# The end of a graph and expert kernel: skipping empty chunks in one branch, three score parts, four sets of diagonals

## The chip, the core and the metric

The kernel runs on one core of a Trainium2 chip. The metric is the device time of one execution, in microseconds, lower is better. The median of three runs before the change is 2325.63 us (2320.2 to 2327.69).

The core has five engines with their own instruction streams, which wait for one another by counters in semaphores: TensorE (PE, matrix products), VectorE (DVE), ScalarE (ACT), GpSimd (POOL; here it issues the indirect DMAs, which gather or scatter rows by a list of indices) and SyncE (SP; here it issues the plain DMAs).

## What is computed

The input is a matrix x of 6250 rows and 256 columns and two lists of edges. First a graph layer adds to x, then a mixture of experts whose gates come from a graph attention. Cut to what matters:

```python
x = x + L0_gnn(layernorm(x))                  # 100000 sorted edges: gather, weigh, sum by destination, tanh
x3 = layernorm(x)                             # input of the second layer
h = (x3 @ W_gat).reshape(M, HEADS, NUM_EXPERTS)
a_src, a_dst = (h * att_src).sum(-1), (h * att_dst).sum(-1)
e = leaky_relu(a_src[src] + a_dst[dst], 0.2)  # 131072 edges and one loop per node
ee = exp(e - segment_max(e, dst)[dst])
alpha = ee / (segment_sum(ee, dst)[dst] + 1e-16)
agg = segment_sum(h[src] * alpha, dst) + b_gat
scores = layernorm(agg).reshape(M, HEADS, NUM_EXPERTS).mean(1)
topk_s, topk_i = top_k(scores, 2); w = softmax(topk_s)
for ei in range(4):
    g = where(topk_i == ei, w, 0).sum(-1)
    out = out + g * (gelu(x3 @ W1[ei] + b1[ei]) @ W2[ei] + b2[ei])
x = x + out
```

## The kernel before

Nodes are tiled by 128: 49 tiles (NT), the last of them with 106 rows. The program is written out by engine; each engine runs its own part in the order in which the code stands, and the semaphores do the rest.

- **Stage one** (to about 1060 us): 782 steps of 128 edges. GpSimd gathers the rows of a step (L649) into a ring of 32, TensorE multiplies them by a selection (L1603), DVE adds into the sums (L1170) and, between the steps, sorts the 131072 edges of the second graph by destination. `segments` counts them and computes where each node's last edge stands. After the sort the edges lie in 128 rows of `gathered` columns, one row per partition; here `gathered` is 784 of at most 1024.
- **Stage two** (to about 2150 us): GpSimd gathers a row of 24 numbers for each edge (L675), 784 gathers of 128 edges. DVE takes them in turns of 32 columns, `chunk(t)`: running maximum and running sums by destination (scans along the row). ScalarE makes two exponentials per turn (L865, L866), SP stores the running sums of a turn to `sums_d` in DRAM (`store_sums`). There are 32 turns in the code (TURNS); each stands behind its own branch on `gathered > t * CH` (`chunk_or_none`), and a turn that is left out adds the counts it would have made. Meanwhile TensorE and ScalarE compute all experts' outputs, which SP stores as `y_d`.
- **Between the partitions**: the last running values of each partition are turned by TensorE into rows (L1685), DVE scans along the 128 partitions (L1351 to L1362), they are turned back, and the one row of `sums_d` in which a destination passes from one partition to the next is read by GpSimd (L682), mended and written back (L684).
- **Scores**: GpSimd gathers for each node the row of `sums_d` at its last edge (L689), 49 gathers of 128 rows. `score(q, n0, n1)` on DVE makes the gates of the tiles n0 to n1, with three waits for ScalarE in it (exponentials, a square root, exponentials); `PARTS` cuts the 49 tiles into 24 and 25.
- **Sum of the experts** by the gates. Even tiles are DVE's (L1463, four multiply-adds a tile). Odd tiles are TensorE's: ScalarE makes four diagonal matrices of a tile's gates (`diagonals`, L891), TensorE adds x and the four products in a PSUM bank (L1697, L1699), ScalarE copies the bank out (`sum_copy`, L896). There are two sets of diagonals and two banks.
- **The ring**: the experts' outputs and x of a tile lie in one of 23 slots (YR); 16 are loaded while stage two ends, seven (in regA) after the mended row, and each of the other 26 after the tile that had its slot has been stored (`load_tile`, `store_out`; `LEAD` says how many stores go ahead of a load).

ScalarE's order at the end is: a part's exponentials and root, then that part's diagonals and copies, then the next part's exponentials. DVE's is score, sums, score, sums.

Of the kernel before, what the change touches and what calls it, by code (L numbers as in the profile page):

```python
# [22 lines left out]
P = 128  # L23
# [5 lines left out]
BIG = 1e30  # L29
# [35 lines left out]
def gnn_moe(nc, x, src, dst, edge_weight, gnn_w, gnn_gamma, gnn_beta, w_gat, att_src, att_dst, b_gat,  # L65
# [112 lines left out]
    with ctx:  # L178
# [137 lines left out]
        lastk = sb("lastk", [P, 1])  # L316
        sidx = sb("sidx", [P, NT], u32)
# [55 lines left out]
        PARTS = ((0, NT // 4 * 2), (NT // 4 * 2, NT))  # L373
# [6 lines left out]
        diag = regE[:, 0:2 * NE * P].rearrange("p (a e c) -> p a e c", a=2, e=NE)  # L380
# [67 lines left out]
        s_esum = [sem("s_esum0"), sem("s_esum1")]  # L448
# [21 lines left out]
        def _(sp):  # L470
# [46 lines left out]

            sp.wait_ge(s_so, SORTED)
# [72 lines left out]
            for t in range(FT - 1, TURNS):  # L591
                store_sums(t, t % 2)
            sp.wait_ge(s_fixed, 16)
            def store_out(k):
                m = P if k < NT - 1 else LAST
                sp.wait_ge(s_cmbp if k % 2 else s_cmb, k // 2 + 1)
# [18 lines left out]
        def _(pool):  # L615
# [39 lines left out]
            pool.wait_ge(s_adz, 16 * 2)  # L655
# [24 lines left out]
            for s in s_lcd:  # L680
                pool.wait_ge(s, 16 * (TURNS // 2 + 1))
# [12 lines left out]
        def _(act):  # L694
# [190 lines left out]
            def diagonals(n):  # L885

                j = n // 2
                if j >= 2:
                    act.wait_ge(s_sum, j - 1)
                for e in range(NE):  # L890
                    ins = act.activation(diag[:, j % 2, e, :], ident[:, :], ACT.Copy, scale=gate(n)[:, e:e + 1])  # L891
                ins.then_inc(s_diag, 1)

            def sum_copy(n):
                act.wait_ge(s_sum, n // 2 + 1)
                act.activation(ring(n % YR)[:, NE, :], bank[2 + n // 2 % 2][:, 0:D], ACT.Copy).then_inc(s_cmbp, 1)  # L896

            for q, (n0, n1) in enumerate(PARTS):
# [3 lines left out]
                act.activation(f4[3][:, hs], f4[3][:, hs], ACT.Exp).then_inc(s_mx, 1)  # L902
                act.wait_ge(s_sqv, q + 1)
                act.activation(t49[:, 0, n0:n1], t49[:, 0, n0:n1], ACT.Sqrt, bias=eps[:, :], scale=1.0).then_inc(s_sqa, 1)
                act.wait_ge(s_ma, 2 * q + 2)
                act.activation(f4[2][:, hs], f4[2][:, hs], ACT.Exp).then_inc(s_mx, 1)
                act.wait_ge(s_gate, q + 1)
# [9 lines left out]
        def _(dve):  # L917
# [201 lines left out]
            def segments():  # L1119
# [14 lines left out]
                v(dve.tensor_copy(runp[:, 0:1], runi[:, :]))  # L1134
                v.mark(dve.tensor_scalar(runp[:, 3:4], runp[:, 0:1], -1.0, float(RUN), ALU.mult, ALU.add))
# [141 lines left out]
            v(dve.memset(last[:, H:W], 0.0))  # L1277
# [66 lines left out]
            v(dve.tensor_scalar(cf[:, 2:3], nfirst[:, :], runp[:, 0:1], None, ALU.is_equal))  # L1344
            v(dve.tensor_tensor(cf[:, 2:3], cf[:, 2:3], keep[:, 0:1], ALU.mult))
            v(dve.tensor_scalar(cf[:, 2:3], cf[:, 2:3], -1.0, BIG, ALU.add, ALU.mult))
            v.mark(dve.tensor_copy(cin[:, 2, :], cf[:, 2:3].to_broadcast([P, LF])))
            dve.tensor_copy(cin[:, 3, :], neg[:, 0:1].to_broadcast([P, LF])).then_inc(s_cin, 1)  # L1348
# [5 lines left out]
            v(dve.tensor_tensor_scan(crow[:, 6, 1:P + 1], crow[:, 2, 0:P], crow[:, 0, 0:P], -BIG, ALU.add, ALU.max))  # L1354
            v(dve.tensor_tensor(crow[:, 4, 0:P], crow[:, 6, 0:P], crow[:, 2, 0:P], ALU.add))
            v.mark(dve.tensor_tensor(crow[:, 4, 0:P], crow[:, 4, 0:P], crow[:, 6, 1:P + 1], ALU.subtract))
            v(dve.tensor_tensor(crow[:, 5, 0:P], crow[:, 0, 0:P], crow[:, 6, 1:P + 1], ALU.subtract))
            dve.sem_inc(s_ce, 1)
            dve.wait_ge(s_cx, 1)
            v(dve.tensor_tensor(crow[:, 1, 0:P], crow[:, 1, 0:P], crow[:, 5, 0:P], ALU.mult))  # L1360
            v(dve.tensor_tensor_scan(crow[:, 7, 1:P + 1], crow[:, 4, 0:P], crow[:, 1, 0:P], 0.0, ALU.mult, ALU.add))
            dve.tensor_tensor(crow[:, 0, 0:P], crow[:, 6, 0:P], crow[:, 3, 0:P], ALU.add).then_inc(s_cb, 1)  # L1362
# [28 lines left out]

            def score(q, n0, n1):
# [79 lines left out]
            for q, (n0, n1) in enumerate(PARTS):  # L1472
                score(q, n0, n1)
                combine(n0, n1)
# [3 lines left out]
        def _(pe):  # L1478
# [212 lines left out]
            for n in range(1, NT, 2):  # L1691
                j, b = n // 2, n % YR
                pe.wait_ge(s_diag, j + 1)
                pe.wait_ge(s_yl[b], loaded(n))
                if j >= 2:
                    pe.wait_ge(s_cmbp, j - 1)
                pe.matmul(bank[2 + j % 2][:, 0:D], ident[:, :], ring(b)[:, NE, :], start=True, stop=False)  # L1697
                for e in range(NE):
                    ins = pe.matmul(bank[2 + j % 2][:, 0:D], diag[:, j % 2, e, :], ring(b)[:, e, :], start=False, stop=e == NE - 1)  # L1699
# [26 lines left out]
```

## Time and profile before

| | |
|---|---|
| median of the runs | 2325.63 us |
| the profiled execution: its own time, its span | 2322.04 us, 2320.2 us |
| busy in the span: PE, DVE, ACT, POOL | 80%, 45%, 45%, 70% |
| the chain that ended last, by engine | POOL 63%, issue 21%, PE 7%, DVE 3%, ACT 3%, DMA 2% |
| indirect DMAs of GpSimd | 782 + 784 + 49 + 49 and three single ones |

The page counts from the start of the span. The chain is followed back from the last instruction: each step names what released the one after it, and "issue" is time in which an engine waited for nothing that the profile shows. The timeline lists the instructions one by one: start, duration, engine, line, and in square brackets the idle time before it with what ended it. PEclk is TensorE's granted clock as a share of full speed.

### The profile page before, as it was taken

To read this page: it belongs to the slowest core of one execution; us is meant where nothing else is said; L and a number is where in the kernel's file an instruction comes from. 1 tells how busy PE (TensorE), PEld (TensorE's weight loads), DVE (VectorE), ACT (ScalarE), POOL (GpSimd) and SP (SyncE) were. 2 spreads that over 40 slices of the span, in tenths; PEclk is the share of its full clock that TensorE was granted. 3 is DMA by queue.
4 is the path that set the end of the run, shared out by engine and by line. 5 is a ranking of instruction groups with operands and counts; after the bars stand their busy time and mean duration, and the time that the engine had idled before them with its cause. 6 is when DMAs were issued, how large, how long until landed. Compare 5 with 4: busy or idle time off the path is not lost.

```text
span 2320.2 us, 32674 instructions
## 1 busy us (share of the span) xinstructions
PE 1861.2 (80%) x8909; PEld 1560.0 (67%) x8909; DVE 1046.8 (45%) x3873; ACT 1036.5 (45%) x3267; POOL 1618.9 (70%) x1683
## 2 busy tenths in 40 slices
PE   1678889888989778778999999999999899860045
PEld 0678779778878777767767777777776676650034
DVE  7666666566565666655600322322231221313266
ACT  8565666767667666304342333333332322320033
POOL 0777777777777777773777777777777777777350
PEclk6555555665555555555589999999999999985567
DMA  9833333333333333344322212222221121226447
GB/s 282 233 103 103 103 103 105 103 103 103 105 103 106 103 103 103 103 119 140 91 47 46 60 38 57 60 49 45 60 56 38 35 60 35 60 44 202 142 125 286
DMA packets 144920, 229.52 MB, mean 99 GB/s; under 512 B 42314, under 2 KB 101465, under 8 KB 144644
## 3 DMA queue, kind: packets, MB, share of 16 engines
q0 software_dynamic: 65856, 112.98, 21.0%
q1 hardware_dynamic: 78916, 114.93, 14.4%
q8 instruction: 49, 0.80, 0.1%
q14 instruction: 99, 0.81, 0.1%
HBM read 166.83 MB, written 60.96 MB: 98 GB/s over the span
## 4 chain that ended last, share of the span: by engine, by line
POOL 63%; issue 21%; PE 7%; DVE 3%; ACT 3%; DMA 2%; SPq 0%; POOLq 0%; DVEq 0%; ACTq 0%
POOL grow L675 32%; POOL regC L649 28%; PE bank L1603 3%; PE bank L1699 2%; POOL adst_d L660 2%; ACT regA L706 1%; POOL grow L689 1%; DMA regC<-x_d,regE 1%; PE bank L1697 1%; PE bank L1520 1%; PE bank L1546 1%; ACT regB L796 0%; DMA x_d<-regA 0%; ACT ol L723 0%; PE bank L1573 0%
## 5 line engine op out<-in xcount | busy, mean ns | idle before, releaser
L649 POOL DMA_INDIRECT regC<-x_d,regE x782 | 764.7, 978 | 291.2 <-issue 235.3
L675 POOL DMA_INDIRECT grow<-node_d,srt x784 | 752.3, 960 | 238.9 <-issue 238.9
L1603 PE MATMUL bank<-regC 128*128 128x64 f32 x3128 | 680.8, 402 | 167.5 <-DMA regC<-x_d,regE 151.7
L1603 PEld LDWEIGHTS bank<-regC 128*128 128x128 f32 x3128 | 650.1, 312 | 192.2 <-DMA regC<-x_d,regE 165.8
L723 ACT ACTIVATE ol<-iof,sint 128x128 bf16<-128x128 f32 x1024 | 398.7, 389 | 69.1 <-PE bank L1514 60.2
L1650 PE MATMUL bank<-regB,regC 128*128 (+2 forms) x1600 | 385.7, 393 | 35.3 <-ACT ol L837 34.7
L1170 DVE TENSOR_TENSOR regB<-regB,bank 128x128 f32 x782 | 224.1, 287 | 386.7 <-PE bank L1603 382.2
L837 ACT ACTIVATE ol<-bank,b1s 128x256 f32<-128x256 f32 (+1 forms) x400 | 176.4, 475 | 469.9 <-PE bank L1661 461.2
L1660 PE MATMUL bank<-regC,ol 128*128 128x256 f32 x1568 | 385.5, 389 | 0.5 <-ACT ol L837 0.5
L1650 PEld LDWEIGHTS bank<-regB,regC 128*128 128x128 f32 x1600 | 298.9, 196 | 114.2 <-ACT ol L837 43.8
L1660 PEld LDWEIGHTS bank<-regC,ol 128*128 128x128 f32 x1568 | 293.0, 193 | 71.1 <-issue 31.9
L724 ACT ACTIVATE ohf<-iohi,kint 128x50 bf16<-128x50 f32 x1024 | 331.9, 324 | 0.0
L1028 DVE TENSOR_SCALAR regC<-iof,regE 128x64 f32<-128x64 f32 x782 | 255.1, 328 | 7.8 <-issue 7.3
L1076 DVE TENSOR_TENSOR srt<-srt 128x256 f32<-128x256 f32 x612 | 255.6, 418 | 0.0
L1300 DVE COPY regA<-grow 128x384 f32<-128x384 f32 x50 | 32.0, 640 | 401.0 <-DMA grow<-node_d,srt 397.7
L1314 DVE TENSOR_TENSOR ohf<-regA,ol 128x512 f32<-128x512 f32 x25 | 17.4, 697 | 319.2 <-ACT ol L866 319.2
L1661 PE MATMUL bank<-regC,ones 1*128 1x256 f32 x392 | 136.0, 426 | 0.0
L1661 PEld LDWEIGHTS bank<-regC,ones 1*128 1x128 f32 x392 | 57.3, 182 | 65.1 <-issue 65.1
L743 ACT ACTIVATE regB<-bank 128x512 f32<-128x512 f32 (+1 forms) x26 | 13.4, 571 | 163.0 <-PE bank L1546 163.0
L1685 PE MATMUL bank<-ident,cin 128*20 128x128 f32 x4 | 1.0, 410 | 96.1 <-DVE cin L1348 96.1
L660 POOL DMA_INDIRECT adst_d<-tab,sidx x49 | 48.2, 983 | 42.3 <-DVE tab L1254 28.0
L865 ACT ACTIVATE ol<-ol 128x128 f32<-128x128 f32 x32 | 9.9, 309 | 142.7 <-DVEq L1311 132.2
(311 smaller groups left out, 1560.2 us busy)
## 6 DMA issues: line engine op xcount, KB each, us to landing
y_d<-regA SPq DMA_DIRECT2D x49, 512.0 KB, 3.5
x_d<-regA SPq DMA_DIRECT2D x14, 896.0 KB, 5.2
grow<-node_d,srt POOLq DMA_INDIRECT x784, 2.4
regC<-x_d,regE POOLq DMA_INDIRECT x782
sums_d<-regA SPq DMA_DIRECT2D x32, 384.0 KB, 3.8
regA<-in_x_dram SPq DMA_DIRECT2D x12, 896.0 KB, 11.8
regB<-y_d SPq DMA_DIRECT2D x20, 512.0 KB, 5.9
regC<-y_d SPq DMA_DIRECT2D x14, 512.0 KB, 8.3
```

The source lines that it names most:

```text
L649: pool.indirect_dma_start(rows[:, k % RS, :], None, x1_d, bass.IndirectOffsetOnAxis(ap=step_src[:, k:k + 1], axis=0)).then_inc(s_row[g % R ...
L675: pool.indirect_dma_start(gslot(h)[:, t, :], None, node_d, bass.IndirectOffsetOnAxis(ap=srcu[:, h * HT + t:h * HT + t + 1], axis=0)).then_ ...
L723: act.activation(ol[:, h % 2, t, :], iof[:, :], ACT.Sign, bias=lof[:, c:c + 1], scale=1.0)
L724: ins = act.activation(oh[:, h % 2, t, :], iohi[:, :], ACT.Sign, bias=hif[:, c:c + 1], scale=1.0)
L837: act.activation(hh[:, m, 0:T], bank[m][:, 0:T], ACT.Gelu, bias=b1s[:, e, m:m + 1], scale=1.0).then_inc(s_hh, 1)
L1028: return dve.tensor_scalar(onehot[:, k % OS, :], iof[:, 0:WN], stcol[:, 1, k:k + 1], stcol[:, 2, k:k + 1], ALU.is_equal, ALU.mult).then_in ...
L1076: dve.tensor_tensor(out[at], x[at], y[at], op).then_inc(s_so, 1)
L1170: dve.tensor_tensor(acc[:, :, bass.ds(w, WN)], acc[:, :, bass.ds(w, WN)], slot(k).rearrange("p (k n) -> p k n", k=KD), ALU.add).then_inc(s ...
L1603: ins = pe.matmul(slot(k)[:, m * WN:(m + 1) * WN], rows[:, k % RS, m * P:(m + 1) * P], onehot[:, k % OS, :], start=True, stop=True)
L1650: ins = pe.matmul(bank[m][:, 0:T], w1s[:, e, k, m * P:(m + 1) * P], x3T[:, k, bass.ds(i * TB, T)], start=k == 0, stop=k == KD - 1)
L1660: pe.matmul(bank[4 + a][:, 0:D], hh[:, k, a * P:(a + 1) * P], w2s[:, e, k, :], start=k == 0, stop=False)
L1661: ins = pe.matmul(bank[4 + a][:, 0:D], ones[0:1, 0:P], b2s[0:1, e, :], start=False, stop=True)
```

## The change

- **Branches** (`chunks`): the 32 turns stand in four groups of eight, and in a group each turn's branch lies inside the one before. Where a turn is left out, one branch leads to code that adds the counts of all turns left in the group.
- **Wait of the row's read**: `segments` computes how many turns there are (`lcw`, seven small operations more), and GpSimd waits for the stores of these alone. SP stores all 32 as before, each now behind the store two turns earlier, and SP waits for all of them before the seven loads into regA. At the start SP fills `sums_d` with zeros (12.6 MB).
- **Between the partitions**: two of the four inputs of the turn are made before the first chunk; three of the four turned rows are read where they are instead of copied.
- **Score**: two copies go; the ranks of the four experts come from three differences over all experts (ten operations) instead of six pairs (25).
- **Parts** of 9, 16 and 24 tiles. DVE sums 2, 6 and 12 of them, TensorE 7, 10 and 12 (20 and 29 in all, 25 and 24 before), with four sets of diagonals and four banks. ScalarE makes the next part's exponentials and root between its copies, at the copies that `PAUSES` lists.
- **Ring**: a lead of two stores instead of four.

DVE's order where a turn begins and where the last group ends. Before, in the last turn and after it (`last` holds a turn's last running values, `cin` is what TensorE turns):

```order
L1323 COPY regA<-ol 128x32x4
L1324 COPY last<-regA 128x24
L1331 UNCONDITIONAL_BRANCH
L1333 UNCONDITIONAL_BRANCH
L1331 COMPARE_AND_BRANCH
L1288 SCALAR_TENSOR_TENSOR regA<-sint,regA 128x32 x4
...
L1324 COPY last<-regA 128x24
L1331 UNCONDITIONAL_BRANCH
L1333 UNCONDITIONAL_BRANCH
L1341 COPY cin<-last 128x4
```

And now:

```order
L1390 COPY regA<-ol 128x32x4
L1391 COPY last<-regA 128x24
L1398 COMPARE_AND_BRANCH
L1355 SCALAR_TENSOR_TENSOR regA<-sint,regA 128x32 x4
...
L1391 COPY last<-regA 128x24
L1398 UNCONDITIONAL_BRANCH
L1402 UNCONDITIONAL_BRANCH x8
L1413 COPY cin<-last 128x4
```

Each turn had two jumps and a compare behind it. Now only a compare lies between two turns of a group; the jumps of all eight stand at the group's end, and three copies follow instead of eight operations.

ScalarE's order at the scores (`s_ma`, `s_sqv`: DVE has got as far as the exponentials, the root; `s_gate`: the gates are there; `s_sum`: TensorE has summed a tile). Before, from the first part's exponentials on:

```order
L901 ACTIVATE regA<-regA 128x96 [waits s_ma]
L902 ACTIVATE regA<-regA 128x96
L904 ACT_TABLE_LOAD
L904 ACTIVATE t<-t,eps 128x24 [waits s_sqv]
L906 ACT_TABLE_LOAD
L906 ACTIVATE regA<-regA 128x96 [waits s_ma]
L891 ACTIVATE regE<-ident,regA 128x128 [waits s_gate]
L891 ACTIVATE regE<-ident,regA 128x128 x7
L896 ACTIVATE regB<-bank 128x256 [waits s_sum]
L891 ACTIVATE regE<-ident,regA 128x128 [waits s_sum]
L891 ACTIVATE regE<-ident,regA 128x128 x3
L896 ACTIVATE regB<-bank 128x256 [waits s_sum]
```

Now, at the third part's exponentials:

```order
L926 ACTIVATE regA<-bank 128x256 [waits s_sum]
L920 ACTIVATE regE<-ident,regA 128x128 [waits s_sum]
L920 ACTIVATE regE<-ident,regA 128x128 x3
L926 ACTIVATE regA<-bank 128x256 [waits s_sum] x2
L933 ACTIVATE regA<-regA 128x96 [waits s_ma]
L934 ACTIVATE regA<-regA 128x96
L926 ACTIVATE regA<-bank 128x256 [waits s_sum]
L937 ACT_TABLE_LOAD
L937 ACTIVATE t<-t,eps 128x24 [waits s_sqv]
L926 ACTIVATE regB<-bank 128x256 [waits s_sum]
L940 ACT_TABLE_LOAD
L940 ACTIVATE regA<-regA 128x96 [waits s_ma]
```

Before, a later part's exponentials stand behind all copies of the part ahead of it; now the third part's stand behind the eighth of that part's ten, and the root behind the ninth.

The diff, cut to its core:

```diff
-        PARTS = ((0, NT // 4 * 2), (NT // 4 * 2, NT))
+        PARTS = ((0, 9), (9, 25), (25, NT))
+
+        def spread(n0, n1, count):
+
+            return tuple(n0 + (2 * i + 1) * (n1 - n0) // (2 * count) for i in range(count))
+
+        BY_DVE = (spread(0, 9, 2), spread(9, 25, 6), spread(25, NT, 12))
+        DG = 4
+        PAUSES = (1, 3, 5, 15, 16)
+        BY_PE = tuple(tuple(n for n in range(n0, n1) if n not in own) for (n0, n1), own in zip(PARTS, BY_DVE))
+        DVE_ALL = [n for own in BY_DVE for n in own]
+        PE_ALL = [n for own in BY_PE for n in own]
+
+        def summed(n):
+
...
+            sp.dma_start(sums_d[0:E2, :].rearrange("(p t) w -> p (t w)", p=P).rearrange("p (q z) -> p q z", z=P),
+                         every(zero[:, 0:P], RUN * W // P)).then_inc(s_adz, 16)
...
-            def store_sums(t, hf):
+            def store_sums(t, hf, before=None):
                 sp.wait_ge(s_lc, t + 1)
+                sp.sem_inc(s_begun, 1)
+                sp.wait_ge(s_lcd[hf], 16 * (t // 2 + 1) if before is None else before)
...
+            for a in s_lcd:
+                sp.wait_ge(a, 16 * (TURNS // 2 + 1))
...
-            LEAD = 4
+            LEAD = 2
...
-            for s in s_lcd:
-                pool.wait_ge(s, 16 * (TURNS // 2 + 1))
+            pool.wait_ge(s_lcw, 1)
+            made = [pool.value_load(lcw[0:1, a:a + 1], min_val=16, max_val=16 * (TURNS // 2 + 1)) for a in range(2)]
+            for a in range(2):
+                pool.wait_ge(s_lcd[a], made[a])
...
+            copied = 0
+            def copy_next(coming, pauses):
+
+                nonlocal copied
+                if copied in pauses:
+                    next(coming, None)
+                sum_copy(PE_ALL[copied])
+                copied += 1
+
+            for _ in weights(0):
+                pass
+            for q in range(len(PARTS)):
                 act.wait_ge(s_gate, q + 1)
-                odd = range(n0 + 1, n1, 2)
-                for n in odd:
+                coming = weights(q + 1) if q + 1 < len(PARTS) else iter(())
+                for n in BY_PE[q]:
                     diagonals(n)
-                    if n > odd[0]:
-                        sum_copy(n - 2)
-                sum_copy(odd[-1])
+                    if PE_ALL.index(n) >= copied + DG - 1:
+                        copy_next(coming, PAUSES)
+                if q + 1 < len(PARTS):
+                    while copied <= PE_ALL.index(BY_PE[q][-1]):
+                        copy_next(coming, PAUSES)
...
+                v.mark(dve.tensor_scalar(lcw[:, 0:1], t49[:, 1, 0:1], 16.0, 16.0, ALU.mult, ALU.add))
...
-            def chunk_or_none(t):
+            def chunks(t, end):
 
                 before_n = v.n
                 with dve.If(gathered > t * CH):
                     chunk(t)
+                    if t + 1 < end:
+                        chunks(t + 1, end)
                 with dve.Else():
-                    dve.sem_inc(s_v, v.n - before_n)
-                    dve.sem_inc(s_sc, 1)
-                    dve.sem_inc(s_lc, 1)
-
-            for t in range(TURNS):
-                chunk_or_none(t)
+                    for _ in range(t, end):
+                        dve.sem_inc(s_v, (v.n - before_n) // (end - t))
+                    dve.sem_inc(s_sc, end - t)
+                    dve.sem_inc(s_lc, end - t)
+                assert (v.n - before_n) % (end - t) == 0
+
+            NEST = 8
+            for t in range(0, TURNS, NEST):
+                chunks(t, t + NEST)
 
             v.mark(dve.tensor_copy(cin[:, 0, 0:H], last[:, 0:H]))
...
-            v.mark(dve.tensor_copy(crow[:, 0:4, 0:P], bank[0][0:LF, :].rearrange("p (a b) -> p a b", a=4)))
+            turned = bank[0][0:LF, :].rearrange("p (a b) -> p a b", a=4)
...
-                v.mark(dve.tensor_copy(he(fa), es[:, :, 2 * H:W]))
-                v(dve.tensor_copy(he(fb), tb[:, :, 0:HE]))
-                v.mark(dve.tensor_tensor(g3(fa), g3(fa), bc(f[2]), ALU.mult))
-                v(dve.tensor_tensor(g3(fb), g3(fb), bc(f[3]), ALU.mult))
+                v.mark(dve.tensor_tensor(nhe(he(fa)), nhe(es[:, :, 2 * H:W]), nhe(h3(f[2])), ALU.mult))
+                v(dve.tensor_tensor(nhe(he(fb)), nhe(tb[:, :, 0:HE]), nhe(h3(f[3])), ALU.mult))
...
-                v(dve.memset(f[1], 0.0))
-                for a in range(NE):
-                    for b in range(a + 1, NE):
-                        v(dve.tensor_tensor(t[2], sco[:, :, b], sco[:, :, a], ALU.is_gt))
-                        v.mark(dve.tensor_tensor(rk[:, :, a], rk[:, :, a], t[2], ALU.add))
-                        v(dve.tensor_scalar(t[3], t[2], -1.0, 1.0, ALU.mult, ALU.add))
-                        v(dve.tensor_tensor(rk[:, :, b], rk[:, :, b], t[3], ALU.add))
+                won = f[3].rearrange("p (n e) -> p n e", e=NE)
+                v.mark(dve.tensor_copy(rk, every(iof[:, 0:NE], C)))
+                for d in range(1, NE):
+                    v(dve.tensor_tensor(won[:, :, 0:NE - d], sco[:, :, d:NE], sco[:, :, 0:NE - d], ALU.is_gt))
+                    v(dve.tensor_tensor(rk[:, :, 0:NE - d], rk[:, :, 0:NE - d], won[:, :, 0:NE - d], ALU.add))
...
-            def combine(n0, n1):
-
-                for a in range(n0, n1, 4):
-                    pair = range(a, min(a + 4, n1), 2)
+            def combine(own):
+
...
-            for n in range(1, NT, 2):
-                j, b = n // 2, n % YR
+            for j, n in enumerate(PE_ALL):
+                b, m = n % YR, (P if n < NT - 1 else LAST)
                 pe.wait_ge(s_diag, j + 1)
                 pe.wait_ge(s_yl[b], loaded(n))
-                if j >= 2:
-                    pe.wait_ge(s_cmbp, j - 1)
-                pe.matmul(bank[2 + j % 2][:, 0:D], ident[:, :], ring(b)[:, NE, :], start=True, stop=False)
+                if j >= DG:
+                    pe.wait_ge(s_cmbp, j - DG + 1)
+                pe.matmul(bank[2 + j % DG][:, 0:D], ident[:, :], ring(b)[:, NE, :], start=True, stop=False)
                 for e in range(NE):
```

## Rows read from the trace of the kernel before

**Rows 1.** The chain of waits, its end: start, us, engine, what

```profile
2165.58 2.23 issue
2168.63 2.86 issue
...
2212.03 2.34 DMA grow<-sums_d,eidx
...
2284.76 1.29 ACT regE L891 x4
```

**Rows 2.** Timeline, last chunk to carry: start, us, engine, line, operation

```profile
2162.78 0.18 DVE L1324 COPY last<-regA 128x24 f32<-128x24 f32 x1
...
2171.78 0.17 DVE L1341 COPY cin<-last 128x4 f32<-128x4 f32 x1 [8.82 <-DVEq L1334]
...
2172.95 1.03 PE L1685 MATMUL bank<-ident,cin 128*20 128x128 f32 x4 [96.14 <-DVE cin L1348]
2174.01 0.68 DVE L1351 COPY regE<-bank 20x512 f32<-20x512 f32 x1 [1.12 <-PE bank L1685]
...
2175.25 0.94 POOL L682 DMA_INDIRECT frow<-sums_d,fidx  x1 [23.67 <-DMA sums_d<-regA]
...
2178.26 0.20 DVE L1364 COPY cout<-bank 128x40 f32<-128x40 f32 x1 [0.49 <-PE bank L1689]
2178.49 0.17 DVE L1366 COPY fx<-frow 128x4 f32<-128x4 f32 x1
```

**Rows 3.** Timeline, first and last of the wait for the row ends

```profile
2183.28 0.97 POOL L689 DMA_INDIRECT grow<-sums_d,eidx  x1 [1.41 <-DMA sums_d<-arow,fidx]
...
2214.47 0.26 DVE L1402 TENSOR_TENSOR regA<-grow,regA 128x96 f32<-128x96 f32 x1 [33.84 <-DMA grow<-sums_d,eidx]
```

**Rows 4.** Timeline, the first score: widths and its end

```profile
2217.86 0.56 DVE L1413 TENSOR_TENSOR regA<-regA 128x384 f32<-128x384 f32 x1
...
2227.36 0.20 DVE L1439 TENSOR_TENSOR t<-regA 128x24 f32<-128x24 f32 x1
...
2232.34 0.25 DVE L1443 TENSOR_REDUCE t<-regA 128x24 f32<-128x96 f32 x1
...
2234.81 0.99 ACT L891 ACTIVATE regE<-ident,regA 128x128 f32<-128x128 f32 x3 [1.55 <-DVEq L1452]
```

**Rows 5.** Timeline, sums of tiles: TensorE, the second score, DVE

```profile
2236.14 1.22 PE L1697 MATMUL bank<-regB,ident 128*128 128x256 f32 x2 [57.92 <-ACT regE L891]
...
2240.53 0.59 PE L1697 MATMUL bank<-regB,ident 128*128 128x256 f32 x2
...
2242.69 0.59 PE L1697 MATMUL bank<-regB,ident 128*128 128x256 f32 x2
...
2262.11 0.59 PE L1697 MATMUL bank<-regB,ident 128*128 128x256 f32 x2
...
2265.24 0.26 DVE L1407 TENSOR_TENSOR regA<-grow,regA 128x100 f32<-128x100 f32 x1 [7.79 <-ACT regA L902]
...
2284.82 5.34 DVE L1463 SCALAR_TENSOR_TENSOR regB<-regB,regA 128x256 f32<-128x256 f32 x12
```

**Rows 6.** DMA issues: queue, count, KB each, us to landing

```profile
sums_d<-regA SPq DMA_DIRECT2D x32, 384.0 KB, 3.8
...
out_dram<-regB SPq DMA_DIRECT2D x20, 128.0 KB, 4.3
...
out_dram<-regC SPq DMA_DIRECT2D x14, 128.0 KB, 6.8
```

**Rows 7.** Windows: us, busy (x) by engine, PEclk, DMA share, GB/s

```profile
60.00:70.00 10.00, 0.00 (x0) 0.00 (x0) 4.45 (x13) 6.73 (x26) 7.87 (x8) 0.50 1.15 183
100.00:150.00 50.00, 39.11 (x229) 38.28 (x228) 34.86 (x124) 31.00 (x119) 38.11 (x40) 0.50 0.37 103
2265.00:2285.00 20.00, 0.00 (x0) 0.00 (x0) 17.23 (x56) 3.61 (x7) 0.00 (x0) 0.57 1.05 405
```

**Rows 8.** Timeline of GpSimd, the first gather of all

```profile
56.27 1.72 POOL L649 DMA_INDIRECT regC<-x_d,regE  x1 [53.18 <-DMA x_d<-regA]
```

More of the change, by code:

```diff
@@ L447, in gnn_moe @@
                              "s_fst", "s_fixed")]
-        s_esum = [sem("s_esum0"), sem("s_esum1")]
+        s_esum = [sem(f"s_esum{q}") for q in range(3)]
+        s_lcw = sem("s_lcw")
         s_dis, s_uns, s_gnn, s_ham = [sem(n) for n in ("s_dis", "s_uns", "s_gnn", "s_ham")]
@@ L885, in diagonals, with weights @@
             def diagonals(n):
-                j = n // 2
-                if j >= 2:
-                    act.wait_ge(s_sum, j - 1)
+                j = PE_ALL.index(n)
+                if j >= DG:
+                    act.wait_ge(s_sum, j - DG + 1)
                 for e in range(NE):
-                    ins = act.activation(diag[:, j % 2, e, :], ident[:, :], ACT.Copy, scale=gate(n)[:, e:e + 1])
+                    ins = act.activation(diag[:, j % DG, e, :], ident[:, :], ACT.Copy, scale=gate(n)[:, e:e + 1])
                 ins.then_inc(s_diag, 1)
             def sum_copy(n):
-                act.wait_ge(s_sum, n // 2 + 1)
-                act.activation(ring(n % YR)[:, NE, :], bank[2 + n // 2 % 2][:, 0:D], ACT.Copy).then_inc(s_cmbp, 1)
-            for q, (n0, n1) in enumerate(PARTS):
+                j = PE_ALL.index(n)
+                act.wait_ge(s_sum, j + 1)
+                act.activation(ring(n % YR)[:, NE, :], bank[2 + j % DG][:, 0:D], ACT.Copy).then_inc(s_cmbp, 1)
+            def weights(q):
+                n0, n1 = PARTS[q]
                 hs = slice(n0 * H, n1 * H)
@@ L1134, in segments @@
                 v(dve.tensor_copy(runp[:, 0:1], runi[:, :]))
+                v(dve.tensor_scalar(q49[:, 0:1], runp[:, 0:1], 1.0 / CH, 0.5 - 0.5 / CH, ALU.mult, ALU.add))
+                v(dve.tensor_copy(t49[:, 0, 0:1], q49[:, 0:1]))
+                v(dve.tensor_scalar(q49[:, 1:2], t49[:, 0, 0:1], 0.5, 0.25, ALU.mult, ALU.add))
+                v(dve.tensor_copy(t49[:, 1, 0:1], q49[:, 1:2]))
+                v.mark(dve.tensor_scalar(lcw[:, 0:1], t49[:, 1, 0:1], 16.0, 16.0, ALU.mult, ALU.add))
+                v(dve.tensor_tensor(t49[:, 2, 0:1], t49[:, 0, 0:1], t49[:, 1, 0:1], ALU.subtract))
+                v(dve.tensor_scalar(lcw[:, 1:2], t49[:, 2, 0:1], 16.0, 16.0, ALU.mult, ALU.add))
+                dve.sem_inc(s_lcw, 1)
                 v.mark(dve.tensor_scalar(runp[:, 3:4], runp[:, 0:1], -1.0, float(RUN), ALU.mult, ALU.add))
@@ L1276, in _ @@
             v.mark(dve.memset(last[:, 0:H], -BIG))
-            v(dve.memset(last[:, H:W], 0.0))
+            v.mark(dve.memset(last[:, H:W], 0.0))
+            v.mark(dve.tensor_copy(cin[:, 3, :], neg[:, 0:1].to_broadcast([P, LF])))
+            v(dve.tensor_scalar(cf[:, 2:3], nfirst[:, :], runp[:, 0:1], None, ALU.is_equal))
+            v(dve.tensor_tensor(cf[:, 2:3], cf[:, 2:3], keep[:, 0:1], ALU.mult))
+            v(dve.tensor_scalar(cf[:, 2:3], cf[:, 2:3], -1.0, BIG, ALU.add, ALU.mult))
+            v(dve.tensor_copy(cin[:, 2, :], cf[:, 2:3].to_broadcast([P, LF])))
             gathered = dve.value_load(runi[0:1, 0:1], min_val=1, max_val=RUN)
@@ L1390, in g3, with nhe @@
                 return ap.rearrange("p (g e) -> p g e", e=NE)
+            def nhe(ap):
+                if ap.shape[2] == H:
+                    return ap.unsqueeze(3).to_broadcast([P, ap.shape[1], H, NE])
+                return ap.rearrange("p n (h e) -> p n h e", h=H)
             def score(q, n0, n1):
@@ L1452, in score @@
                 dve.sem_inc(s_gate, 1)
-            def combine(n0, n1):
-                for a in range(n0, n1, 4):
-                    pair = range(a, min(a + 4, n1), 2)
+            def combine(own):
+                for a in range(0, len(own), 2):
+                    pair = own[a:a + 2]
                     for e in range(NE):
@@ L1689, in _ @@
             pe.transpose(bank[1][:, LF:2 * LF], crow[:, 7, 0:P], ident[0:LF, 0:LF]).then_inc(s_cbt, 1)
[L1691 to L1692 removed]
+            for j, n in enumerate(PE_ALL):
+                b, m = n % YR, (P if n < NT - 1 else LAST)
                 pe.wait_ge(s_diag, j + 1)
                 pe.wait_ge(s_yl[b], loaded(n))
[L1695 to L1697 removed]
+                if j >= DG:
+                    pe.wait_ge(s_cmbp, j - DG + 1)
+                pe.matmul(bank[2 + j % DG][:, 0:D], ident[:, :], ring(b)[:, NE, :], start=True, stop=False)
                 for e in range(NE):
[L1699 removed]
+                    ins = pe.matmul(bank[2 + j % DG][:, 0:D], diag[:, j % DG, e, :], ring(b)[:, e, :], start=False, stop=e == NE - 1)
                 ins.then_inc(s_sum, 1)
```

39 lines of the change are left out of this document (25 added, 14 removed).

## The prediction

> **What bounds the kernel now.** I read four views: the chain of waits, then the timeline of the last 170 us, then windows, then the DMA issues. The chain has 63% on GpSimd's gathers, and the change leaves their number (782 and 784) alone, so what it can win lies behind the last gather of the edges, from 2150 us on. There the path is: last chunk of DVE (its last copy ends at 2162.96), an empty stretch to 2171.78, the carry between partitions, GpSimd's patch of one row, the gathers of the row ends, the score of part one, the sums of its tiles, score and sums of part two [rows 1 to 5]. In the empty stretch the reader is to see pieces of 2.23 and 2.86 us called "issue": DVE waits for nothing but its own branches over chunks 25 to 31, which hold no edges (gathered is 784 columns, 24.5 chunks). From 2183.28 the first score waits 33.84 us in all for 24 gathers, and TensorE does no tile before 2236.14. The second score stands 7.79 us behind ScalarE, which still makes diagonals of part one.
>
> **From the last chunk to the first gather.** Seven branch-overs take 8.8 us today, 2162.96 to 2171.78 [rows 2]; two of them have the pieces of 2.23 and 2.86, so the other five cost about 0.75 each. After the change one branch goes over all seven bodies and lands on code that adds the counts. Bounds: 0.75 if it is like the cheap ones, 0.75 + 2.23 + 2.86 = 5.8 if it meets both long pieces. I take one cheap branch and one long one, 0.75 + 2.9, 3.7 with rounding: it goes farther than any of the seven, and the nearest rows for a far one are the long pieces. Won: 5.1. Next, the eight small copies ahead of TensorE become three (1.17 us from 2171.78 to TensorE's 2172.95 by the same spacing; I take 0.65 off), and the copy of 512 columns (0.68) becomes one of 128, 0.4 off [rows 2]. Together 6.1.
>
> The Trainium skill (Runtime: NRT & Kernel Launch, section Instruction fetch mechanics) says that code is fetched ahead in a straight line and that a taken branch out of the window makes the engine wait for the page. The two long pieces among seven short jumps agree with it, and by it the far jump pays too: that speaks against the cheap bound, and the sum by it is the one I took.
>
> What is late next? GpSimd's read of one row waited for all 32 stores, until 2175.25. It now waits only for those of chunks that ran: store 24 goes out at 2163.0, lands 3.8 later [rows 6], and the read then takes the 3.24 us that lie between its issue and its use at 2178.49 [rows 2], so 2170.1, before the carry at 2178.3 - 6.1 = 2172.2. It stays hidden. ScalarE gets the seven empty turns' exponentials at once instead of one by one; by the 0.32 of one of its diagonals [rows 1] a turn of two takes some 0.6, all seven 4.2 from 2166 on, and the carry needs it at 2170: hidden, or 0.5 if not. SP stores each stale chunk only after the one two before has landed: three more rounds of 3.8 us after 2167 plus the last, about 2181; today the seven tiles' loads start behind the patch, at 2183. First gather: 2183.28 - 6.1 = 2177.2.
>
> **Parts of 9, 16 and 24.** Gathers go out every 1.25 us (2183.28 to 2212.03 for 23 of them), and a score starts 2.44 after the issue of its last one (2214.47) [rows 1, 3]. So score one starts at 2177.2 + 8 x 1.25 + 2.4 = 2189.6, score two (25th gather) at 2209.6, score three (49th) not before 2239.6. A score of 24 tiles takes 20.3 (2214.47 to 2234.81). Ranks are 4.98 of it (2227.36 to 2232.34), 24 operations of about 0.20; ten operations of at most 0.26 replace them, 2.5, and two copies of 384 columns go (0.6): 17.0 are left. From 0.20 at 24 columns and 0.56 at 384, one column costs 1.0 ns [rows 4]. The passes over 16, 4 and 1 columns a tile add up to about 8.4 us of column time at 24 tiles, the remaining 8.6 do not shrink: 14.2 for 16 tiles, 11.8 for 9.
> - Part one: gates at 2201.4; DVE's two tiles take 8 x 0.45 = 3.6 (12 in 5.34 [rows 5]) and end before score two can start. Hidden.
> - Part two: gates at 2209.6 + 14.2 = 2223.8. TensorE starts 1.33 behind ScalarE's first diagonal, its first tile takes 4.4, the next 2.2, then one per 2.16 (2242.69 to 2262.11 is nine) [rows 4, 5]. It runs at the lower clock first because it stood idle: the mean granted clock is 0.57 of full speed in the idle window 2265 to 2285, so mostly the lower of its two levels, 1.2 of 2.4 GHz [rows 7], and there is an idle gap of some 5 us here too. ScalarE makes score three's first exponentials only after the copy of the eighth of these ten tiles: 2223.8 + 1.33 + 4.4 + 2.2 + 6 x 2.16 + 0.4 + 0.6 = 2245.7. This is later than the gathers (2239.6 + 1.3), so DVE stands about 5 us.
> - Part three: 17.0 less about 1.3 for its first three operations and exponentials is 15.7, gates at 2261.4. It has 12 tiles on TensorE as part two of before has, so it needs what that needed: 2284.76 to the span's end 2320.2, 35.4 [rows 1]. DVE's 12 tiles (21.5) lie beside TensorE's (28). End: 2296.8.
>
> The four sets of diagonals and banks win nothing in the steady 2.16: TensorE is already back to back there. They are priced at nothing between -1 and +0.5 us; what they carry is that ScalarE may stand in a score's wait without TensorE running dry.
>
> **Ring reload.** The 26 later tiles come in as early ones go out. Before, DMA moved 405 GB/s at a share of 1.05 for this [rows 7]. A lead of two stores instead of four gives a period of (landing + 0.95)/2; landing is 4.3 to 6.8 [rows 6], so 2.6 to 3.9 us. At 2.7 the load of tile 47 goes out at about 2275 and lands at 2282; TensorE wants it at 2289. Hidden, with 7 us of slack. Gathers of parts two and three lie beside these loads; I add 1 us.
>
> **The fill of the sums.** SP now writes 12.6 MB of zeros behind the reload of x, beside the first gathers, which bound that stage (1.25 each, DMA share 0.37). From 60 to 70 us such a fill ran: 183 GB/s at a share of 1.15, and eight gathers still went out, 7.87 busy [rows 7, 8]; less their 1.05 MB the fill had 78 GB/s, so the new one takes some 160 us, 129 gathers. Price: 0.03 each by that row, 4 us, or 0.77 each by the first gather (1.72 against 0.95), 99 us. I take zero: the window with the fill in it is the nearer row, and the lead of 24 rows in the ring absorbs late landings. DVE's seven new scalar operations, 1.4 us, lie under the same lead.
>
> **Sum.** -6.1 (chain to first gather) - 17.3 (parts, ranks and the two copies) + 1 is -22.4, from the profiled 2322.04 to 2299.6. The median of the runs, 2325.63, lies 3.6 above that execution; a median on its scale would be 2303. I predict 2302.
>
> **Rivals.**
> - Earlier exponentials (0.18): TensorE stays at the higher clock across the short gap (2.4 us) and the far branch is cheap (2 to 3 us). Then the gathers end score three's wait: 2296. Against it: the window that shows the clock falling between parts.
> - Late reload (0.17): the landing of stores is 6 us and more, period 3.5 to 3.9; tile 47 arrives 6 to 14 us late. 2313. For it: the row of 6.8; against it: that row was taken at a share of 1.05, which the slower pace relieves.
> - It does not do what it says (0.08): late reload, and the far branch meets both long pieces: 2313 + 2 + what the gathers lose beside the loads, 3: about 2319 to 2324, no change that can be told.
> - Slower, by the fill (0.07): it takes GpSimd's time at issue. It decides from 0.18 us per gather (129 x 0.18 eats the gain); at 0.3 it is 39 us, 2341. For it: the gather of 1.72. Against it: eight gathers in the ten microseconds from 60.
> - The forecast itself: 0.50, on its own 2297 to 2309.
>
> The Trainium skill (DMA: Bandwidth & Descriptors, section Queues, rings and completion order) says that each DMA engine takes the queues that have work in turn, a packet at a time, so a long fill cannot shut the gathers out. The eight gathers of that window agree; by that rule the slower rival has only its issue time left, which is why it gets 0.07.
>
> **How the numbers follow.** A measurement of this kernel tells about 0.3% from no change, 7 us. Faster: 0.50 + 0.18 + 0.17 = 0.85; same 0.08; slower 0.07. The range takes in the cheap branch below and late reload above: 2290 to 2314.
>
> **What would show it.** First gather of row ends at 2175 to 2179 in the new trace; one stretch of 3 to 5 us between the last chunk and the copies; scores of about 12, 14 and 17 us with starts near 2190, 2210 and a wait of DVE for ScalarE near 2241; TensorE's last tile near 2291; the gathers of the first stage still 1.25 apart between 90 and 250 us. I am wrong if the first stage ends later than before, if TensorE waits for a load in part three, or if the stretch of branches is still 8 us.

## The result, and the profile after

The changed kernel takes 2318.16 us in the median (2317.34 to 2319.24), the kernel before 2325.63 on the same chip: ratio 0.9967, interval 0.9957 to 0.9977. It is faster by 7.5 us; forecast were 2302 us and a range of 2290 to 2314. The direction held, the time lies outside the range, and two thirds of the gain are missing.

The profiled execution has 2317.34 us and a span of 2315.5. Its chain of waits first, start and duration of a step and what it waited for; these are four late steps of it:

```profile
2166.81 4.64 issue
...
2246.64 4.97 DMA grow<-sums_d,eidx
2287.14 4.82 DMA out_dram<-regB
2292.28 13.36 DMA regB<-x_d
```

The chain of [rows 1] leads into ScalarE's and TensorE's work, and the kernel before ended with ScalarE's copy of TensorE's last sums (its timeline):

```profile
2315.04 0.38 ACT L896 ACTIVATE regB<-bank 128x256 f32<-128x256 f32 x1 [1.77 <-PE bank L1699]
```

This chain ends with a store, and behind it a load of 13.36 us. The timeline of VectorE shows who waited for that load (L1391: last chunk, L1413: carry, L1478: first use of a part's gathers, L1536: sums of its tiles):

```profile
2166.07 0.18 DVE L1391 COPY last<-regA 128x24 f32<-128x24 f32 x1
2174.09 0.17 DVE L1413 COPY cin<-last 128x4 f32<-128x4 f32 x1 [7.84 <-issue]
...
2200.53 0.20 DVE L1478 TENSOR_TENSOR regA<-grow,regA 128x36 f32<-128x36 f32 x1 [18.93 <-DMA grow<-sums_d,eidx]
2217.80 0.23 DVE L1478 TENSOR_TENSOR regA<-grow,regA 128x64 f32<-128x64 f32 x1 [1.50 <-DMA grow<-sums_d,eidx]
2251.70 0.26 DVE L1478 TENSOR_TENSOR regA<-grow,regA 128x96 f32<-128x96 f32 x1 [7.28 <-DMA grow<-sums_d,eidx]
...
2291.59 0.49 DVE L1536 SCALAR_TENSOR_TENSOR regB<-regB,regA 128x256 f32<-128x256 f32 x1 [2.40 <-DMA regB<-x_d]
2305.67 3.23 DVE L1536 SCALAR_TENSOR_TENSOR regB<-regB,regA 106x256 f32<-106x256 f32 x7 [13.59 <-DMA regB<-x_d]
```

The last row is tile 48, the one with 106 rows: VectorE stands 13.59 us for it. ScalarE's last copy of TensorE's sums had started at 2297.91, 7.8 us before:

```profile
2297.91 0.38 ACT L926 ACTIVATE regB<-bank 128x256 f32<-128x256 f32 x1 [1.77 <-PE bank L1772]
```

And SyncE's queue, with the load's issue and the stores behind it:

```profile
2292.28 0.37 SPq L607 DMA_DIRECT2D regB<-x_d  x1
2292.69 8.78 SPq L623 DMA_DIRECT2D out_dram<-regB  x5
...
2309.07 1.30 SPq L623 DMA_DIRECT2D out_dram<-regB  x3
```

The first gather of row ends, on GpSimd:

```profile
2184.99 0.97 POOL L718 DMA_INDIRECT grow<-sums_d,eidx  x1 [2.01 <-DMA sums_d<-arow,fidx]
```

Two distances make all runs comparable: from the last chunk's copy to the first gather of row ends, and from that gather to the span's end (the differences of the rows' starts).

| kernel | last chunk's copy | to first gather | to the end | span |
|---|---|---|---|---|
| before [rows 2, 3] | 2162.78 | 20.5 | 136.9 | 2320.2 |
| forecast, on that execution | 2162.8 | 14.4 | 120.6 | 2297.8 |
| after | 2166.07 | 18.9 | 130.5 | 2315.5 |

Of the 17.7 us between forecast and span, 3.3 are the start of this stretch, 4.5 the way to the first gather, and 9.9 the end. The 3.3 I take mostly for scatter: over the twelve kernels below that copy starts between 2161.52 and 2165.29, and all but b_full and b_fill have the same stages ahead of it as the changed kernel. Its 2166.07 lies 0.8 above all of them, so that is not shown in full. A later end of the first stage, which the prediction named as a sign of being wrong, can be told no better: its last gather went out at 1059.44 against 1058.01 before, but in the ten kernels below with the changed first stage at 1055.73 to 1060.07.

### The profile page after: what moved, and what is told of

Same layout as the page of the kernel before. It is cut to its first block, busy times and chain, and to the rows that moved or that the text cites. A ratio compares the mean times of both kernels' runs of the same rounds, so it can differ in the third digit from the quotient of the medians.

```text
span 2315.5 us, 32861 instructions
## 1 busy us (share of the span) xinstructions
PE 1864.4 (81%) x8959; PEld 1562.1 (67%) x8959; DVE 1038.2 (45%) x3869; ACT 1047.2 (45%) x3298; POOL 1624.6 (70%) x1683
## 4 chain that ended last, share of the span: by engine, by line
POOL 62%; issue 20%; PE 8%; DMA 3%; ACT 3%; DVE 3%; POOLq 0%; SPq 0%; DVEq 0%; ACTq 0%
POOL grow L701 32%; POOL regC L675 25%; PE bank L1676 4%; POOL grow L718 2%; POOL adst_d L686 2%; DMA regC<-x_d,regE 2%; ACT regA L735 1%; PE bank L1593 1%; ACT ol L752 1%; PE bank L1772 1%; DMA regB<-x_d 1%; PE bank L1619 1%; ACT regB L825 0%; ACT ohf L753 0%; PE bank L1646 0%
## 5 line engine op out<-in xcount | busy, mean ns | idle before, releaser
L1676 PEld LDWEIGHTS bank<-regC 128*128 128x128 f32 x3128 | 643.1, 309 | 204.7 <-DMA regC<-x_d,regE 176.7
```

The costliest lines, as they stand in the source:

```text
L1676: ins = pe.matmul(slot(k)[:, m * WN:(m + 1) * WN], rows[:, k % RS, m * P:(m + 1) * P], onehot[:, k % OS, :], start=True, stop=True)
```

## Experiments

Each change stands on the changed kernel or, where the label begins with b_, on the kernel before. `a_full` is the base of most. Ratios are to the kernel before, run beside each (its median there 2320.4 to 2320.8), with a 95% interval. A distance from first gather to end is read from one profiled execution of each.

**The last tile's load.** a_full and b_full:

```
 def load_tile(n):
-    b, m = n % YR, (P if n < NT - 1 else LAST)
+    b, m = n % YR, P
```

> The changed kernel, with the last tile loaded in 128 rows instead of 106 (the 22 rows more are written to DRAM before and never stored). Theory A: the 106-row load is spread over few DMA engines (while it is the only load, the trace shows 50 GB/s at a share of 0.1), and this alone ends the run: 13.4 us to land. Then the load lands about 4.5 us after its issue, DVE ends its last tile near 2301 instead of 2309, and the time falls by 7 to 9 us, to about 2310. Rival B: the load is late because the queue behind it is full (26 tiles at 2.7 us each): it still needs 10 us and more, time within 2 us of 2318.

Measured: 2306.96 us, ratio 0.9939 (0.9917 to 0.996); first gather to end 123.0 against 130.5. The interval overlaps that of the changed kernel (0.9957 to 0.9977) a little; the rows decide. The load of tile 48, issued at 2287.78, is used 5.7 us later:

```profile
2293.45 3.23 DVE L1536 SCALAR_TENSOR_TENSOR regB<-regB,regA 106x256 f32<-106x256 f32 x7 [5.94 <-DMA regB<-x_d]
```

The five stores behind it take 2.47 us instead of 8.78 (SyncE's queue):

```profile
2287.78 0.43 SPq L607 DMA_DIRECT2D regB<-x_d  x1
2288.25 2.47 SPq L623 DMA_DIRECT2D out_dram<-regB  x5
```

Theory A holds: with the same queue in front of it, the load in 128 rows takes 5.7 us instead of 13.4, so it was its shape and not a full queue. VectorE still waits 5.94 for it, so the reload is late even without the slow landing.

> The kernel before, with the same edit. Theory A: no change (within 2 us of 2325), since TensorE's last copy at 2315.42 comes after DVE's last tile (2312.7) there, so that the slow load lies beside TensorE's work; DVE's wait of 4.5 us for the load goes. Rival: DVE's end, and not TensorE's, set the store of the last tile: 3 to 4 us faster.

Measured: 2321.49, ratio 1.0 (0.999 to 1.001). VectorE's wait for the load is gone, but the time stays, as theory A had it. In the kernel before, the same slow load (issued at 2296.68) had lain beside TensorE's last tiles; VectorE's timeline there has it:

```profile
2310.65 2.05 DVE L1463 SCALAR_TENSOR_TENSOR regB<-regB,regA 106x256 f32<-106x256 f32 x4 [4.50 <-DMA regB<-x_d]
```

**The reload's lead.** a_lead4 (on a_full) and after_lead4 (on the changed kernel, last tile in 106 rows):

```
-LEAD = 2
+LEAD = 4
```

> a_full with four stores ahead of each load (as before the change) instead of two. Theory P (the reload's pace is half of a store's landing, 4.5 to 5 us, plus the issues: 2.7 us a tile in a_full): with four ahead the pace is 2.0, the load of tile 48 goes out 5 to 10 us earlier than 2287.8, DVE's waits for loads (1.25 + 2.57 + 5.94 us) go, and the end comes 1.5 to 3 us earlier, held then by TensorE's last copy (about 2295) and the stores. Rival G (the faster loads lie in the way of the gathers of parts two and three): the third score starts 2 to 4 us later than 2246.9, no gain or 2 us slower.

Measured: 2304.06, ratio 0.9923 (0.9907 to 0.994), first gather to end 120.2. The intervals of the two ratios overlap, but the load of tile 48 goes out at 2278.58, 9.2 earlier, and no wait for a load is left on VectorE: theory P, though the pace is 2.3 a tile and not 2.0 (26 loads from 2220.17 to 2278.58). The third score starts 0.67 later (2247.56), behind a first gather that is 0.90 later: nothing speaks for rival G.

> The changed kernel with four stores ahead of a load instead of two, and nothing else (tile 48 loaded in 106 rows). Theory (two causes in a row hold the changed kernel's end: the reload's pace of 2.7 us a tile, and the 13 us of the 106-row load at its end; either one taken away hides the other): the load of tile 48 goes out near 2279, lands near 2292, and DVE ends its last tile near 2296, beside TensorE's last copy: as a_lead4, 2304 to 2306, ratio 0.992 to 0.994. Rival (only the slow load counts): 2314 to 2318.

Measured: 2303.18, ratio 0.9923 (0.9906 to 0.9939), first gather to end 119.2. The load is as slow as ever, issued at 2276.89 and used at 2292.12, and VectorE waits 8.30 for it:

```profile
2292.12 3.23 DVE L1536 SCALAR_TENSOR_TENSOR regB<-regB,regA 106x256 f32<-106x256 f32 x7 [8.30 <-DMA regB<-x_d]
```

It ends at 2295.35, beside ScalarE's last copy at 2295.02. So one constant takes back 10 us by the ratios (0.9967 to 0.9923), and with it the time after the first gather is the forecast's 120.6 or better. Full rows on top of it win nothing (120.2 in a_lead4), so the slow load alone costs nothing here; the pace alone still costs some 3 us (123.0 in a_full).

**The branches.** a_nest1 (groups of one, on a_full) and l4_nest4 (groups of four, on a_lead4):

```
-NEST = 8
+NEST = 1      # a_nest1;  NEST = 4 in l4_nest4
```

> a_full with every turn's branch standing by itself again (groups of one instead of eight). Theory P (a far jump pays several fetches of code, seven near ones some more): the stretch from the last chunk's copy to the first copy of the carry is 8.8 us instead of 7.84, and the time 1 us longer than a_full's. Rival by the prediction's price of a far jump (3.7): 5 us longer. Rival R: the stretch is not set by the branches, and stays at 7.8.

Measured: 2304.35, ratio 0.9923 (0.99 to 0.9946), stretch 6.96 against 7.70 in a_full. All three expectations miss: without nesting the stretch is shorter, not longer. The intervals of the two ratios overlap, so the time cannot tell them apart.

```profile
2170.58 0.17 DVE L1413 COPY cin<-last 128x4 f32<-128x4 f32 x1 [6.96 <-DVEq L1404]
```

The chain shows two long pieces, at the fourth and at the seventh jump:

```profile
2165.78 1.84 issue
...
2168.91 1.37 issue
```

The pieces of the nested form, in the chain of the changed kernel, are the 4.64 shown above for the far jump, increments of some 0.1 each, 0.7 together, and one more that the forecast had not seen. By the order of the code it is the jump of the last turn that ran over its own other branch:

```profile
2172.13 1.65 issue
```

> a_lead4 with groups of four turns instead of eight: the jumps past empty turns go over three bodies and over four. Theory D (what a jump costs goes with its distance, and the whole way is the same): stretch between the last chunk's copy and the carry's first copy 7 to 8 us, as with groups of one (6.96) and eight (7.4 to 7.8); time as a_lead4. Theory J (each far jump pays about 4.5 us): 10 us and more, 3 us slower.

Measured: 2300.7, ratio 0.9916 (0.9899 to 0.9933). The stretch is 5.61, shorter than either theory said:

```profile
2168.71 0.17 DVE L1413 COPY cin<-last 128x4 f32<-128x4 f32 x1 [5.61 <-DVEq L1404]
```

One piece of 3.64 is left. ScalarE's empty turns, which start as VectorE counts them, show that the jump over the first three bodies ends 1.24 us after the last chunk's copy (2162.92), and that the one over the next four cost this piece:

```profile
2164.16 0.31 ACT L894 ACTIVATE ol<-ol 128x128 f32<-128x128 f32 x1 [5.83 <-DVEq L1405]
...
2168.62 0.31 ACT L894 ACTIVATE ol<-ol 128x128 f32<-128x128 f32 x1 [2.87 <-DVEq L1405]
```

Theory J (4.5 a far jump, 10 in all) falls. Over all forms the whole way costs 5.6 to 8.9 us, and the number of jumps does not order them: one far jump 7.3 to 7.8, two 5.6, seven 7.0 and 7.1 in this code and 8.8 to 8.9 in the code before. Why seven cost less here than before was not tried.

**The fill of the sums.** b_fill:

```
+sp.dma_start(sums_d[0:E2, :]..., every(zero[:, 0:P], RUN * W // P)).then_inc(s_adz, 16)
+sp.wait_ge(s_adz, 16 * 3)     # ahead of the stores
-pool.wait_ge(s_adz, 16 * 2)
+pool.wait_ge(s_adz, 16 * 3)
```

> The kernel before, with the zero fill of the sums alone (12.6 MB beside the first gathers; GpSimd's scatters and SP's stores of sums wait for it). By the prediction: nothing, the first stage's last gather stays at 1058 and the time within 2 us of 2325. Rival, from the profile of the changed kernel: the first stage ends 1.4 us later and the gathers of the edges another 2: 2327 to 2329.

Measured: 2321.4, ratio 0.9999 (0.9989 to 1.0008). Windows of the kernel before and of this one (us busy of PE, PEld, DVE, ACT, POOL, then the granted clock, DMA share, GB/s):

```profile
100.00:150.00 50.00, 39.11 (x229) 38.28 (x228) 34.86 (x124) 31.00 (x119) 38.11 (x40) 0.50 0.37 103
```

```profile
100.00:150.00 50.00, 38.16 (x225) 37.53 (x226) 32.84 (x118) 28.66 (x110) 37.90 (x40) 0.50 1.01 329
```

The same 40 gathers go out at 329 GB/s as at 103, and the first stage's last one at 1058.53 against 1058.01. The forecast's zero stands.

**Loads beside the first gathers.** a_late:

```
 sp.wait_ge(s_fixed, 16)
+sp.wait_ge(s_esum[0], 16 * PARTS[0][1])
```

> a_full, with SP's seven loads into regA held back until the nine gathers of part one have landed. Theory L (the loads make these gathers land late): the ninth gather lands about 2.4 us after its issue instead of 5.5, the first score starts 3 us earlier, and with it the first store and the whole chain of store and load up to tile 48: time 2 us less. Theory G (the third score's gathers hold the end): first score earlier, end unchanged within 1 us. Rival: the landing stays at 5 us and more, since the row's own gather is slow.

Measured: 2306.48, ratio 0.9931 (0.9915 to 0.9948), first gather to end 122.5 against 123.0. The ninth gather, issued at 2194.11, is used at 2196.52; in a_full it went out at 2190.34 and was used at 2195.86:

```profile
2194.11 0.94 POOL L719 DMA_INDIRECT grow<-sums_d,eidx  x1 [0.31 <-issue]
```

So the loads do make the landing 5.5 instead of 2.4, as both theories said, but the second score then waits 4.42 us instead of 1.54 for its own gathers, now beside the loads. The wait is moved, and the end stays within 1 us: theory G as to the time. As to the cause it is not: VectorE still waits 6.03 us for tile 48's load at the end, as in a_full (5.94).

**Diagonals and banks.** a_dg2, `DG = 2` instead of 4:

> a_full with two sets of diagonals and two banks instead of four. By the prediction (the four sets carry only that ScalarE may stand in a score's wait): within 1 us of a_full. Rival: TensorE runs dry while ScalarE waits for the scores, and after each part: 3 to 5 us slower.

Measured: 2307.52, ratio 0.9936 (0.992 to 0.9953), first gather to end 123.7 against 123.0. Priced at nothing; the 0.7 is less than these runs can tell, and the rival's 3 to 5 us fall.

**The third part.** p2 (on a_full) and p2_lead4 (the same with LEAD = 4). The tiles of each engine and ScalarE's pauses have to follow the parts, so all three lines are one edit:

```
-PARTS = ((0, 9), (9, 25), (25, NT))
+PARTS = ((0, 24), (24, NT))
-BY_DVE = (spread(0, 9, 2), spread(9, 25, 6), spread(25, NT, 12))
+BY_DVE = (spread(0, 24, 8), spread(24, NT, 12))
-PAUSES = (1, 3, 5, 15, 16)
+PAUSES = (4, 7, 10)
```

> a_full with two parts of 24 and 25 tiles instead of three (DVE has 8 and 12 of them, TensorE 16 and 13; ScalarE's exponentials of the second score after 4, 7 and 10 copies). Worked out on a_full's pieces: the first score starts 31 us after the first gather and has 17 us, TensorE needs 4.4 + 15 x 2.16 for part one, then has 13 tiles, 28 us: 114 us after the first gather, against 113 with three parts, thus within 2 us of a_full; that would mean that the ranks, the split 20 to 29 and the early exponentials, not the third part, carry the gain. Rival T (the third part carries the predicted 17 us): 10 us slower and more.

Measured: 2326.76, ratio 1.0022 (1.0012 to 1.0031): 143.7 us from first gather to end, 20.7 more than a_full. My sum was made of scores and tiles alone. Among the tiles of part two VectorE waits for loads seven times, 25.3 us in all; the last two:

```profile
2305.64 0.48 DVE L1536 SCALAR_TENSOR_TENSOR regA<-regA 128x256 f32<-128x256 f32 x1 [2.54 <-DMA regA<-x_d]
2311.31 0.48 DVE L1536 SCALAR_TENSOR_TENSOR regB<-regB,regA 128x256 f32<-128x256 f32 x1 [5.18 <-DMA regB<-x_d]
```

The first of the 26 loads goes out at 2238.82 and the last at 2310.07, 2.85 us each; in a_full they ran from 2217.29 to 2287.78, 2.82 each.

> p2 (two parts of 24 and 25 tiles, tile 48 in full rows) with four stores ahead. Theory (p2's 20 us were the reload, which starts 20 us later there; with the pace at 2.0 a tile it is hidden): TensorE works without a stop from the first gates at 2231 on, 29 x 2.16 + 3, to 2297, the end 2301 to 2304, within 2 us of a_lead4. Rival T (the third part saves time for itself): 2315 and more.

Measured: 2310.87, ratio 0.9958 (0.9941 to 0.9974), 127.2 us: neither theory's number. The loads run from 2242.32 to 2294.15, 2.07 each, so the pace was right; but the first one comes behind the first four tiles of a part whose gates are 22 us later (VectorE's first tile at 2230.82 against 2208.79), and starts 22 us later than in a_lead4 (2220.17). Thus the early first part is worth 7 us at this lead and 20.7 at the smaller one. That it earns them because stores, and with them loads, begin earlier is read from the waits: VectorE waits 13.2 us for loads in p2_lead4 and not at all in a_lead4.

**What the readings lead to.** best1, on a_lead4:

```
+NEST = 1
+PARTS = ((0, 9), (9, 29), (29, NT))
+BY_DVE = (spread(0, 9, 2), spread(9, 29, 7), spread(29, NT, 11))
+PAUSES = (2, 5, 6, 11, 15, 18)
```

> a_lead4 with groups of one, parts of 9, 20 and 20 tiles, of which DVE has 2, 7 and 11 and TensorE 7, 13 and 9, and ScalarE's pauses after 2, 5, 6, 11, 15 and 18 copies. Worked out on a_lead4's pieces: second score from about 2219 on, gates 2235.5; TensorE 13 tiles to 2267; third score from 2247.6 on, gates 2265; nine tiles more to 2286.5, DVE's eleven to 2286: end 8 to 10 us earlier than a_lead4, ratio 0.988 to 0.989. Rival (the reload is late again, its last load cannot go out before 2278): DVE and TensorE wait for tiles 45 to 48, 4 to 6 us earlier than a_lead4.

Measured: 2293.83, ratio 0.9883 (0.9867 to 0.99), 112.0 us from first gather to end: faster than both kernels. The branches and the parts of this edit were not run apart. VectorE's tile 48 hardly waits, and TensorE goes from part two into part three with a gap of 1.63 (13.32 in a_full):

```profile
2283.59 2.05 DVE L1536 SCALAR_TENSOR_TENSOR regB<-regB,regA 106x256 f32<-106x256 f32 x4 [0.37 <-DMA regB<-x_d]
```

```profile
2267.05 0.70 PE L1770 MATMUL bank<-regB,ident 128*128 128x256 f32 x2 [1.63 <-ACT regE L920]
```

## Why the prediction was wrong

- **Ring reload: the step that failed.** What failed is "Hidden, with 7 us of slack". The load of tile 47 was said to go out at 2275 and went out at 2290.43, 15.4 later. Of these, 11 are the first gates, with which the chain of stores and loads starts (2212 against 2201.4: 7.8 for the first gather, 3.1 for the landing of the ninth). Another 3.5 are the pace, nearly right at 2.85 a tile against 2.7, but over 24 tiles (the first load went out at 2222.12). TensorE's end moved by 7 only (2297.91 against 2291), and it began tile 47 at 2295.55, 5.1 us after that load went out: the slack was gone. And the load that ends the row was never looked at: tile 48's, which lands in 13.4 where I had put 7 for its neighbour. The trace of before had it, as VectorE's hidden wait of 4.50. Tile 48 is VectorE's, so the sign that I named, TensorE waiting for a load in part three, did not show. Price: 9.9 us at the end. Four stores ahead remove it (after_lead4), and the load in full rows removes most of it (7.5, a_full).
- **The rivals.** "Late reload" had the right place and gave 2313, by a pace of 3.5 to 3.9 that no run shows. "It does not do what it says" (0.08) joined a late reload with a far branch that meets both long pieces, the two steps that did go wrong; its 2319 to 2324 came nearest to the measured 2318.16, though the change can be told from none. Of "earlier exponentials" two parts came true, the clock across the short gap and the third score held by its gathers; the far branch was not cheap.
- **The far branch: mis-sized.** 3.7 forecast, 7.84 measured: 0.43, then 4.64 for the far jump instead of 2.9, 0.7 for the increments, 1.65 for a second jump, and the rest around them. Won: 1.0 of 5.1. Groups of one win 1.9 of the 8.82 in this code, groups of four 3.2.
- **The copies around the carry.** From the carry's first copy to the first gather 10.9 against 11.5; 1.05 was forecast. The read of the one row stayed hidden, as said.
- **Parts and ranks: the time held, in part by luck.** Scores took 11.7, 15.4 and 16.9 us (11.8, 14.2, 17.0 forecast). From first gather to TensorE's last copy are 113 us, forecast 114. Inside, steps were off and cancelled: the third score waited 7.28 for gathers, not for ScalarE, as the last gather beside the loads landed 5.0 after its issue instead of 2.4, and TensorE did not fall to the lower clock in the short gap ahead of part two. p2 and p2_lead4 show that the gain of the cut hangs on the reload (20.7 us or 7), which my sum did not say.
- **Fill and four sets: held**, at a ratio of 0.9999 (b_fill) and within the runs' scatter (a_dg2). The working for the fill was off: beside the gathers it moved some 226 GB/s (329 less 103), not 78, so that it lasts some 56 us by this estimate and not 160.

## What to carry to other kernels

When a change slows a refill, follow the chain from its first transfer to the very last one, with that one's own landing time, and against the consumer that needs it; slack for the last tile but one proves nothing. An odd tail tile can be slow to move and harmless for as long as something longer lies beside it: look for waits that cost nothing today. Price a branch over much code by rows of jumps as long as itself: here one far jump in place of seven won 1.0 us where 5.1 were forecast.

## What the runs showed of the hardware

While tile 48's load of 106 rows was in flight and the stores behind it stood, the changed kernel's DMA engines had a share of 0.13 and moved 52 GB/s:

```profile
2295.50:2298.50 3.00, 2.37 (x11) 1.74 (x10) 0.00 (x0) 0.77 (x2) 0.00 (x0) 1.00 0.13 52
```

Two of 16 engines are 0.125. The Trainium skill (DMA: Bandwidth & Descriptors, section Why a DMA increments its semaphore by 16 and not by 1) says that a transfer uses the largest number of engines up to 16 that divides the outermost dimension of both its sides; for 106 that is 2. The share agrees with it, and so do the 5.7 us from issue to use in 128 rows against 13.4 in 106.

Jumps over one body ran on at 0.5 to 0.8 us each until a long piece of 1.4 to 2.9 came, and one over three bodies took 1.24 without such a piece; over four bodies there was one of 3.64, over seven one of 4.11 to 4.64. The Trainium skill (Runtime: NRT & Kernel Launch, section Instruction fetch mechanics) says that code is fetched ahead in sequence and that a taken branch out of the fetched window waits for its page. That some jumps ran on and others stood agrees with it. No row names a fetch, so this cause is argued and not shown; that the wait grows with the distance is suggested by these few forms, and was not tried any further.

TensorE's clock after a gap, in windows of the changed kernel:

```profile
2230.00:2234.50 4.50, 1.62 (x9) 1.08 (x7) 3.60 (x15) 2.15 (x8) 3.58 (x4) 1.00 0.96 325
...
2269.80:2274.00 4.20, 4.15 (x11) 3.38 (x12) 4.06 (x11) 3.51 (x13) 0.00 (x0) 0.54 0.85 283
```

Over an idle gap of 2.88 us the granted clock stayed at 1.00, the higher level of 2.4 GHz; after one of 13.51 it was 0.54, mostly the lower, 1.2 GHz. The first pair of products after the gap took 0.70 and 1.22 us:

```profile
2234.49 0.70 PE L1770 MATMUL bank<-regC,ident 128*128 128x256 f32 x2 [2.88 <-ACT regE L920]
...
2269.85 1.22 PE L1770 MATMUL bank<-regB,ident 128*128 128x256 f32 x2 [13.51 <-ACT regE L920]
```

I had put both gaps on one price.
